# Sparse feed-forward of a vision tower: biases of the chosen experts added after the transposition instead of by TensorE

**Profile.** The page is one execution under the profiler, slowest core; times in us unless marked ns, Lnnn a source line. Parts: engine busy times, 40 slices in busy tenths (PEclk is TensorE's granted clock), DMA queues, the critical chain, the costliest instruction groups (busy, mean ns, idle before and its releaser), DMA issues.

```text
span 306.6 us, 6602 instructions
## 1 busy us (share of the span) xinstructions
PE 284.7 (93%) x2345; PEld 231.9 (76%) x2345; DVE 193.3 (63%) x430; ACT 163.9 (53%) x321; POOL 126.0 (41%) x128
## 2 busy tenths in 40 slices
PE   7898999999898999999998999899995999999992
PEld 5878876675443556767767988899995999999891
DVE  0754875553768413689968796778485677664236
ACT  2645747763672462657434766476865476444400
POOL 7186377430798001000000089957797134322310
PEclk9999999999999999999999999999999899999998
DMA  7999400007999950900004000093239422221053
GB/s 241 418 440 417 177 3 3 2 2 203 359 201 205 209 97 16 386 36 2 2 0 146 2 0 2 7 394 110 80 99 367 167 70 71 71 84 57 34 165 103
DMA packets 24175, 41.79 MB, mean 136 GB/s; under 512 B 8048, under 2 KB 17880, under 8 KB 23632
## 3 DMA queue, kind: packets, MB, share of 16 engines
q1 hardware_dynamic: 15328, 34.11, 34.5%
q10 hardware_dynamic: 7168, 3.76, 5.8%
q0 software_dynamic: 1648, 3.50, 3.5%
HBM read 31.18 MB, written 10.19 MB: 135 GB/s over the span
## 4 chain that ended last, share of the span: by engine, by line
PE 67%; DVE 11%; ACT 8%; DMA 6%; issue 5%; SPq 2%; DVEq 1%; ACTq 1%; POOL 0%; POOLq 0%
PE ps L1744 10%; PE ps L1745 9%; PE ps L1746 9%; PE ps L1724 4%; PE ps L1730 3%; PE ps L1738 3%; PE ps L1956 3%; PE ps L1987 3%; PE ps L1829 3%; PE ps L1843 3%; PE ps L1807 2%; PE ps L1720 2%; DMA wraw<-moe_down 2%; DMA X<-patches 2%; PE ps L2376 2%
## 5 line engine op out<-in xcount | busy, mean ns | idle before, releaser
L679 POOL TENSOR_TENSOR wslot<-wraw,wslot 128x352 fp32r<-128x352 f32 (+1 forms) x34 | 35.5, 1045 | 2.5
L721 POOL DMA_INDIRECT yd<-yrow,xrow x16 | 17.9, 1119 | 38.9 <-ACT yrow L1086 38.9
L949 ACT ACTIVATE wslot<-wraw 128x1408 fp32r<-128x1408 f32 (+1 forms) x19 | 21.3, 1122 | 3.9 <-DMA wraw<-moe_down 3.0
L1744 PE MATMUL ps<-wslot,xT_hi 128*128 x64 | 22.7, 355 | 0.0
L695 POOL CAST rows<-cst 96x6 uint32<-96x6 f32 x2 | 0.3, 190 | 54.0 <-DVE xlo L1155 54.0
L1745 PE MATMUL ps<-wslot,xT_lo 128*128 x64 | 21.3, 333 | 0.0
L1746 PE MATMUL ps<-wslot,xT_hi 128*128 x64 | 21.2, 332 | 0.0
L1677 DVE TENSOR_TENSOR hp<-sil_t,ps 128x352 f32<-128x352 f32 x16 | 8.3, 521 | 12.7 <-PE ps L1746 5.6
L1956 PE MATMUL ps<-w1a,xn 128*64 x32 | 15.6, 605 | 0.6 <-issue 0.6
L1956 PE MATMUL ps<-w1s,xn 128*64 128x512 f32 x32 | 15.6, 605 | 0.0
L1987 PE MATMUL ps<-w2a,hgT 128*64 x64 | 15.5, 385 | 0.0
(11 more groups left out here) (299 smaller groups left out, 941.1 us busy)
## 6 DMA issues: line engine op xcount, KB each, us to landing
xd<-pad SPq DMA_DIRECT2D x1, 6144.0 KB, 39.5
wraw<-moe_gu SPq DMA_DIRECT2D x7, 704.0 KB, 6.3
w1a<-w1x SPq DMA_DIRECT2D x1, 4096.0 KB, 16.0
w2a<-w2x SPq DMA_DIRECT2D x1, 4096.0 KB, 25.0
wraw<-moe_down SPq DMA_DIRECT2D x6, 384.0 KB, 5.9
wraw<-moe_gu ACTq DMA_DIRECT2D x3, 704.0 KB, 5.3
xrow<-xd SPq DMA_DIRECT2D x16, 128.5 KB, 2.1
fw<-ffn_w SPq DMA_DIRECT2D x2, 1024.0 KB, 10.6
```

What stands on the lines that cost most here:

```text
L679: pool.tensor_tensor(lo[:, piece], raw[:, piece], hi[:, piece].bitcast(F32), ALU.subtract)\
L721: pool.indirect_dma_start(yd, bass.IndirectOffsetOnAxis(xrow[t % ROW_SLOTS][:, EMB:EMB + 1].bitcast(U32), 0), yrow[:, t % 2, :], None).the ...
L949: act.activation(hi, raw, ACT.Copy).then_inc(S["w_hi"], 1)
L1744: pe.matmul(bank, whi, xh, start=first, stop=False)
```

**Old kernel.**

- median of 3 runs: 306.61 us (305.97 to 308.62)
- profiled execution, and its span: 308.4 us, 306.6 us
- TensorE busy: 284.7 us, 93%
- VectorE busy: 193.3 us, 63%
- ScalarE busy: 163.9 us, 53%
- GpSimd busy: 126.0 us, 41%
- TensorE busy from 78 to 88 us, 88 to 97 us, 97 to 113 us: 8.80, 8.21, 15.63 us

**Task.**

```python
last = hidden_states[:, -1, :]
logits = gelu(last @ Wp1 + bp1) @ Wp2 + bp2
sel = argmax(softmax(logits))                    # one of 8 experts an image
h = gelu(einsum('bsh,bhf->bsf', hidden_states, W1[sel]) + b1[sel][:, None, :])   # f: 512
reasoned = einsum('bsf,bfh->bsh', h, W2[sel]) + b2[sel][:, None, :]              # h: 256
return hidden_states + 0.3 * (reasoned @ Wo + bo)
```

**Patch.** The biases are loaded once, in float32, on 8 partitions. Once a half, TensorE multiplies them by the turned one-hot columns, which gives the biases of eight images as columns with the features on partitions; ScalarE copies these to `chosen_bias`. ScalarE only copies the up product out of PSUM, VectorE adds the bias while it takes the transposed result out of PSUM, and ScalarE then applies Gelu in place in SBUF. The second bias is added as VectorE takes the transposed output out of PSUM. GpSimd's splitting of the biases and TensorE's bias products in each pair are gone.

```diff
-            for part in range(PARTS):
-                rows = slice(EXP * part, EXP * part + EXP)
-                pool.dma_start(bias_raw[rows, 0:FFN], b1x).then_inc(S["bias_in"], 16)
-                pool.dma_start(bias_raw[rows, FFN:], b2x).then_inc(S["bias_in"], 16)
+            pool.dma_start(biases[:, 0:FFN], b1x).then_inc(S["bias_in"], 16)
+            pool.dma_start(biases[:, FFN:], b2x).then_inc(S["bias_in"], 16)
...
-            def bias_step(n):
...
+            def bias_columns(t):
+                act.wait_ge(S["bias_mm"], t + 1)
+                act.activation(chosen_bias[:, t, :, :],
+                               ps[:, NORM_BANK[1][t], 80:128].rearrange("p (m i) -> p m i", i=8), ACT.Copy)\
+                   .then_inc(S["bias_chosen"], 1)
...
+                if p == HPAIRS + 1:
+                    bias_columns(1)
                 if p < PAIRS:
                     act.wait_ge(S["f1_mm"], p + 1)
                     if p >= 2:
 
                         act.wait_ge(S["f1_t"], p - 1)
-                    act.activation(hg[:, p % 2, :], ps[:, p % 2, :], ACT.Gelu).then_inc(S["f1_gelu"], 1)
+                    act.activation(hg[:, p % 2, :], ps[:, p % 2, :], ACT.Copy).then_inc(S["f1_copied"], 1)
+                if p == 0:
+                    bias_columns(0)
                 if p == 1:
                     predictor_gelu(1)
                 if 1 <= p <= PAIRS:
                     second_matrix(p - 1)
+                    act.wait_ge(S["f1_sum"], p)
+                    act.activation(hgT[:, (p - 1) % 2, :, :], hgT[:, (p - 1) % 2, :, :], ACT.Gelu)\
+                       .then_inc(S["f1_gelu"], 1)
...
-                if p == PAIRS - 1:
+                if p == PAIRS:
                     act.preload_act_table_set("natural_log_exp_and_others")
...
+            def chosen_biases(p, m0, m1, n):
+
+                i = 2 * (p % HPAIRS)
+                return chosen_bias[:, p // HPAIRS, m0:m1, i:i + 2].unsqueeze(3).to_broadcast([128, m1 - m0, 2, n])
...
-                    for c in range(CH):
-                        last = dve.tensor_copy(dst[:, c], src[:, c, :, 0:SEQ])
-                    last.then_inc(S["r_ready"], 1)
+                    dve.tensor_tensor(dst, src[:, :, :, 0:SEQ], chosen_biases(p - 4, FC, FC + CH, SEQ), ALU.add)\
+                       .then_inc(S["r_ready"], 1)
...
-                    dve.tensor_copy(hgT[:, (p - 1) % 2, :, :],
-                                    ps[:, 2 + (p - 1) % 2, :].rearrange("p (k n) -> p k n", k=FC))\
-                       .then_inc(S["f1_T_ready"], 1)
+                    dve.wait_ge(S["bias_chosen"], (p - 1) // HPAIRS + 1)
+                    dve.tensor_tensor(hgT[:, (p - 1) % 2, :, :].rearrange("p k (i s) -> p k i s", i=2),
+                                      ps[:, 2 + (p - 1) % 2, :].rearrange("p (k i s) -> p k i s", k=FC, i=2),
+                                      chosen_biases(p - 1, 0, FC, SLOT), ALU.add).then_inc(S["f1_sum"], 1)
...
+            def choose_biases(t):
+                if t == 0:
+                    pe.wait_ge(S["bias_in"], 32)
+                pe.wait_ge(S["hot_columns"], t + 1)
+                for m in range(FC + CH):
+                    last = pe.matmul(ps[:, NORM_BANK[1][t], 80 + 8 * m:88 + 8 * m], biases[:, 128 * m:128 * m + 128],
+                                     hotT[:, t, :], start=True, stop=True)
+                last.then_inc(S["bias_mm"], 1)
...
-                if p == 0:
-                    pe.wait_ge(S["bias_ready"], 1)
-                pe.wait_ge(S["hot_columns"], p // HPAIRS + 1)
-                for i in range(2):
-                    last = pe.matmul(ps[64 * i:64 * i + 64, p % 2, :], hotT[:, 2 * p + i, :], bias_parts[:, 0:FFN],
-                                     start=False, stop=True)
                 last.then_inc(S["f1_mm"], 1)
...
-                for i in range(2):
-                    pe.matmul(ps[64 * i:64 * i + 64, 4, 0:EMB], hotT[:, 2 * p + i, :], bias_parts[:, FFN:], start=True,
-                              stop=False)
...
                 if p == 0:
+                    choose_biases(0)
                     variance(1, 1)
...
                 if p == 3:
                     turn_hot(1)
+                if p == HPAIRS:
+                    choose_biases(1)
```

More of the change, by code:

```diff
@@ L54 @@
 EXP, FFN = 8, 512
-PARTS = 3
 FC = FFN // 128
@@ L137 @@
 _at = 0
-for _name, _n in (("ident", 128), ("mean", 128), ("head", CHH), ("block", 128 + CHH), ("iota", PARTS * EXP),
-                  ("ones", 2 * HD), ("later", PARTS - 1), ("alibi", HEADS * SEQ)):
+for _name, _n in (("ident", 128), ("mean", 128), ("head", CHH), ("block", 128 + CHH), ("iota", EXP),
+                  ("ones", 2 * HD), ("alibi", HEADS * SEQ)):
     CONST[_name] = (_at, _at + _n)
@@ L203, in tower @@
         cst = sb("cst", [128, NCONST])
+        sb("above_cst", [128, 18])
         eps = sb("eps", [128, 1])
@@ L226, in tower @@
         pickf = sb("pickf", [8, HALVES])
[L227 to L233, removed]
+        hot = sb("hot", [8, HALVES, EXP])
+        hotT = sb("hotT", [EXP, HALVES, 8])
+        biases = sb("biases", [EXP, FFN + EMB])
+        chosen_bias = sb("chosen_bias", [128, HALVES, FC + CH, 8])
+        sb("above_biases", [128, 48])
         def col(name, a=0, n=1):
@@ L398, in tower @@
             "predictor_in", "bias_in", "route_in", "w1a_in", "w2a_in", "fw_in",
-            "pool_setup", "bias_step", "bias_ready", "dve_step", "act_step",
+            "pool_setup", "bias_mm", "bias_chosen", "dve_step", "act_step",
             "patch_hi", "patch_lo", "tok_mm", "h_ready", "kq_hi", "kq_lo", "xn_hi", "xn_lo",
@@ L409, in tower @@
             "p1_mm", "p1_act", "p2_mm", "p2_logit", "p2_exp", "pick_ready", "hot_ready", "hot_mm", "hot_columns",
-            "pad_zero", "w1_copied", "w1_second", "w2_copied", "f1_mm", "f1_gelu", "f1_t", "f1_T_ready", "f2_mm", "f2_ready", "f2_t",
+            "pad_zero", "w1_copied", "w1_second", "w2_copied", "f1_mm", "f1_copied", "f1_t", "f1_sum", "f1_gelu", "f2_mm", "f2_ready", "f2_t",
             "r_ready", "wo_mm", "ffn_added",
@@ L618, in _ @@
             pool.tensor_scalar(bq1[:, :], col("bq", 0, CH), 1.0, None, ALU.add)
-            bias_step(1)
-            bias_step(2)
             pool.memset(prob[:, :, :, :], 0.0).then_inc(S["pool_setup"], 1)
-            pool.wait_ge(S["kx_dve"], HALVES)
-            bias_step(3)
             for p in range(PAIRS + 3):
@@ L632, in _ @@
                                        ALU.subtract).then_inc(S["shifted"], 1)
[L633 to L636, removed]
                 if p >= 3:
@@ L854, in one_hot_columns @@
                 act.wait_ge(S["hot_mm"], t + 1)
-                act.activation(hotT[:, 8 * t:8 * t + 8, :], ps[0:PARTS * EXP, NORM_BANK[1][t], 64:72].unsqueeze(2)
-                               .to_broadcast([PARTS * EXP, 8, SLOT]), ACT.Copy).then_inc(S["hot_columns"], 1)
+                act.activation(hotT[:, t, :], ps[0:EXP, NORM_BANK[1][t], 64:72], ACT.Copy).then_inc(S["hot_columns"], 1)
+            def bias_columns(t):
[3 more added lines that the diff above has]
+                   .then_inc(S["bias_chosen"], 1)
             act.preload_act_table_set("gelu_and_others")
@@ L1888, in turn_hot @@
                 pe.wait_ge(S["hot_ready"], t + 1)
-                pe.transpose(ps[0:PARTS * EXP, NORM_BANK[1][t], 64:72], hot[:, t, :], ident[0:8, 0:8])\
+                pe.transpose(ps[0:EXP, NORM_BANK[1][t], 64:72], hot[:, t, :], ident[0:8, 0:8])\
                   .then_inc(S["hot_mm"], 1)
+            def choose_biases(t):
[6 more added lines that the diff above has]
+                last.then_inc(S["bias_mm"], 1)
             pe.wait_ge(S["pool_setup"], 3)
@@ L1943, in rows_up @@
                 if p >= 2:
-                    pe.wait_ge(S["f1_gelu"], p - 1)
+                    pe.wait_ge(S["f1_copied"], p - 1)
                 if p == HPAIRS - 1:
@@ L1955, in rows_up @@
                             pe.wait_ge(S["w1_copied"], p + 1)
-                        pe.matmul(ps[64 * i:64 * i + 64, p % 2, :], xn[:, k, slot(2 * p + i)],
-                                  up_weights(p, i, k), start=(k == 0), stop=False)
-                if p == 0:
-                    pe.wait_ge(S["bias_ready"], 1)
-                pe.wait_ge(S["hot_columns"], p // HPAIRS + 1)
-                for i in range(2):
-                    last = pe.matmul(ps[64 * i:64 * i + 64, p % 2, :], hotT[:, 2 * p + i, :], bias_parts[:, 0:FFN],
-                                     start=False, stop=True)
+                        last = pe.matmul(ps[64 * i:64 * i + 64, p % 2, :], xn[:, k, slot(2 * p + i)],
+                                         up_weights(p, i, k), start=(k == 0), stop=(k == CH - 1))
                 last.then_inc(S["f1_mm"], 1)
             def turn_rows(p):
-                pe.wait_ge(S["f1_gelu"], p + 1)
+                pe.wait_ge(S["f1_copied"], p + 1)
                 if p >= 2:
-                    pe.wait_ge(S["f1_T_ready"], p - 1)
```

(8 more changed lines are left out.)

**Estimate beforehand.** It took TensorE's chain as the bound from 97 us, and TensorE's waits for VectorE, the choice and GpSimd before. Saving 2.1 us less 1.05 us added gave 1.1 us gained; it forecast 306.0 us, between 303.7 and 308.7.

**Effect.** New time over old: 1.0116, so slower.

The kernel after takes 309.69 us (median of 4 runs, 308.92 to 310.39) against 306.29 us before: a ratio of 1.0116, 95% interval 1.008 to 1.0152, or 3.4 us slower. Ratios are taken over the runs within 1.5% of each kernel's fastest, so they can differ a little from the ratio of the medians beside them. The two profiled executions lie nearer to each other (309.58 and 308.4 us): in that of before TensorE's clock also fell late, behind 237 us, where the change does not act. So the stage, which is the sparse feed-forward, is read here from its own start, the first up product of the sparse feed-forward (72.25 us before, 71.60 us after), to the mean that closes it.

A forecast was written before the change was run, and what follows sets the result against it.

The forecast's parts named there:

- the delay of the choice: Second half's expert choice: predicted about 1.3 us later, most of it absorbed by a VectorE copy already blocked by GpSimd.
- a copy that was held until 90.40 us: VectorE copy behind the second half's choice, blocked by GpSimd until 90.40 us; predicted to absorb most of the choice's delay.
- ScalarE's extra pass: ScalarE does each activation twice: predicted 0.59 us more a pair, with room for it in the TensorE-bound periods.
- time ahead of 97 us: About 78 to 97 us, where TensorE waits for VectorE, the choice and GpSimd; the bias-product saving there only lengthens waits.
- The sum itself: TensorE chain behind 97 us: 2.1 us saved less 1.05 us for the second half's six products, 1.1 us gained.
- The price of the second group: Second half's six eight-column TensorE products, straight behind the transposition ending the stalled part: predicted to cost about 1.05 us in full.
- VectorE's addition of the bias as it leaves PSUM: VectorE's bias addition from PSUM: predicted to cost what the copy did, from 0.76 us for 576 elements beside a GpSimd subtraction.
- the 2.1 us put on the dropped bias products: TensorE chain behind 97 us: three bias products of 0.33 us and five of 0.23 us removed, 2.1 us saved.
- The rival named: Choice slips past the blocked copy, residuals behind the next GpSimd subtraction, one more 2.36 us wait: about 308 us; no own chance.

**Why the prediction was wrong.**

The prediction was 306.0 us, 303.7 to 308.7, with 0.76 for a change within 1%. The measured 309.69 us lies above the range, 1.16% slower than before.

**The main cause.** The change adds six small TensorE products for each half of the images, which choose the biases. The first group, 1.43 us of TensorE, stands ahead of the variance that starts the second half. With it the second half's choice of experts was made 18.35 us after the start of the stage (the first up product of the sparse feed-forward) instead of 14.98, because a matrix copy and then a step of the choice's softmax on VectorE fell behind the start of GpSimd's subtractions and waited them out (2.83 us instead of 1.52, and 1.60 instead of 0.46). The step had ended with the first of GpSimd's subtractions for the dense weights (the dense subtractions); now it ended with the second, 3.4 us later. The next copy and the residual additions then stood behind the third and fourth dense subtractions instead of the second and third. With the first group put behind the variance, and nothing else changed, the kernel came back to the time before (ratio 1.0006, 0.9958 to 1.0055). With the subtractions replaced by zero fills in both kernels, the change cost nothing measurable (305.08 and 305.05 us).

**The step that failed: the delay of the choice.** The prediction put it at about 1.3 us and let most of it vanish in a copy that was held until 90.40 us anyway. It gave no working for the 1.3 us, which stand beside ScalarE's extra pass, and took no account of what a delay does on its way: a matrix copy, or a softmax step on two SBUF operands, that slips past the start of a 2.4 us subtraction waits for its end. In the trace the softmax step came 2.23 us later (16.52 us into the stage instead of 14.29): 1.1 us by the first group, less the bias product that fell away, 0.6 us by the held copy and 0.5 us by ScalarE's extra Gelu. The second dense subtraction had started 1.50 us behind that step in the kernel before (88.04 against 86.54 us), so by these numbers 1.3 us would just have come ahead of it, and 2.23 us did not. The choice then came 3.37 us later, too much to vanish. ScalarE's pass alone was not what did it: with its Gelu of that pair moved behind the choice's exponential, the step came 0.5 us sooner, the choice no sooner (18.48 us), and the ratio was 1.0122 (1.0034 to 1.0211).

**The first group was left out of the sum.** The prediction said where the two groups stand, and then charged only the second group, since time ahead of 97 us "only lengthens waits". That holds for time saved there: the two bias products of a pair were saved inside waits. It does not hold for time added at the head of a chain that ends those waits. The sum itself, 1.1 us gained, gives 305.5 us; the forecast stood 0.5 us above it, with no term named for that.

**The price of the second group.** The six products of the second half stand between the transposition of an output, for which TensorE waits, and the next up product. They were put at 1.05 us, from two of eight columns in 0.35 us; they took 1.43. And the clock was left out. In the traced execution TensorE finished the down products at 98.1 us, waited until 99.24 and then ran the short products; the granted clock averaged 0.78 of full (between its levels of 1.2 and 2.4 GHz) from 99 to 104 us. Up product, transposition and down product took 5.92 us behind it (2.88 + 1.05 + 1.99) instead of 4.34 (1.87 + 0.59 + 1.88), 1.6 us more. This took up nearly all that the later pairs saved: from that up product to the output projection of the first half it took 15.68 us, 15.84 before the change, and 14.17 with both groups moved. How much of the measured 3.4 us is the clock is not shown: in the traced execution of the kernel before it fell too, later (0.93 of full from 237 to 260 us), and the one run of the kernel after with a granted clock of 0.997 still took 308.92 us. With the second group alone moved into the wait ahead of the output's transposition the clock stayed full there and the kernel lost 0.6% (1.0018 to 1.0102) instead of 1.16%.

**What was right.** VectorE's addition of the bias as it leaves PSUM costs what the copy did, 0.69 us, and was never held by GpSimd. A steady pair on TensorE takes 4.70 us (107.36 to 112.06) instead of 5.25. Of the 2.1 us put on the dropped bias products the stage got about 1.4, read in the run with both groups moved: 1.67 us up to the output projection of the first half (the 14.17 us above against 15.84), less 0.24 us behind it (14.45 us to the closing mean, against 14.21), where the last down product waits for ScalarE, whose copy now stands behind the last Gelu and a table load of 1.28 us.

**The rival named came, in outline.** That the choice slips past the blocked copy and one more 2.36 us wait arises was named as the strongest way to a slower time and put at about 308 us; 0.12 was the chance given to all that is slower by over 1%. The outline was right. The price was too low: the choice lost 3.37 us and not 2.36, and the second group took 1.43 us and not 1.05.

The Trainium skill, page "SBUF — State Buffer", section "SBUF: two separate sides", says that VectorE and GpSimd share one pair of SBUF ports, which one instruction holds to its end while the other engine's fully blocks; it names VectorE's operations with two SBUF inputs and those in a two-port mode. The trace agrees: a copy that takes 0.69 us unhindered took 2.47 us beside GpSimd's third dense subtraction and ended half a microsecond after it, while an addition from PSUM that started 0.12 us behind another of these subtractions (84.03 and 83.91 us) took its usual 0.69 us.

With both groups moved the kernel took 304.75 us, ratio 0.9935 (0.9899 to 0.9972): the change itself was worth having, and its two groups of six products were in the wrong places.

**What to carry to other kernels.**

Work that is added once, to save something in every round, is cheap only where it stands: ask of each added piece which chain starts behind it, and put it behind the operation that another engine is waiting for, or into a wait of its own engine. Where VectorE's SBUF work runs beside long GpSimd operations, lay the two timelines side by side and look which of them starts first, with how much margin: a delay smaller than the margin can vanish, a delay larger than it costs the rest of the held operation, and the next one may follow. A step that waits for the end of such an operation moves by whole rounds of it: here a delay of 2.23 us became 3.37, and 0.5 us taken off it again changed nothing. Where a loss has two parts, move them one at a time and then both: here the ratio went from 1.0116 to 1.0006 and 1.006 by the one or the other, and to 0.9935 by both.

**What the runs showed of the hardware.**

- A step of 8 by 8 elements on VectorE, with SBUF operands only, took 1.60 and 2.23 us when GpSimd's subtraction had started shortly ahead of it, and 0.46 to 0.62 us in the four other kernels with subtractions, where it met only the last 0.4 to 0.6 us of one. In all six it ended 0.02 or 0.03 us behind the end of a subtraction: its size does not protect it. A MAX8 with one SBUF operand of the same size took 0.16 us in the middle of a subtraction (84.82 us, kernel after), as it does elsewhere.
- A product of 8 rows and 8 columns with a new 128-column float32 weight costs 0.24 us on the chain (1.43 us for six); two with 128 rows took 0.35 us. Why the six cost more each is not shown.
- TensorE's clock fell to the lower level in a kernel whose profile shows TensorE 93% busy: during six short products that followed a wait of 1.1 us, or half a microsecond behind them, in the traced executions of the kernel after, of that with the first group moved (0.78 of full from 97 to 99 us) and of that with the Gelu moved (0.71 from 99 to 104 us). With the second group inside that wait it stayed full there, in two kernels, and so it did in the kernel after with zero fills, where the same products stood in their old place without a wait ahead of them (the up product behind them took 1.87 us). These are single executions.
- The landing of the dense weights moves GpSimd's subtractions: their start lay 12.3 to 12.5 us into the stage in five executions and at 10.8 us in one, so what is held by them can differ from run to run.
